# Two long cross layers: query first, values and late keys behind the first scores, another order of steps beside a value unit

**Trace summary.** How to read it: one execution, slowest core, us unless ns; L and a number is a source line. 1 busy time by engine, 2 the same in 40 slices (tenths; PEclk the granted TensorE clock), 3 DMA queues, 4 the chain that set the end, 5 groups by cost and what they waited for, 6 DMA issues and landing times.

```text
span 1523.1 us, 34464 instructions
## 1 busy us (share of the span) xinstructions
PE 1445.4 (95%) x14200; PEld 1097.6 (72%) x14200; DVE 972.9 (64%) x1853; ACT 948.9 (62%) x1440; POOL 9.7 (1%) x22
## 2 busy tenths in 40 slices
PE   6899998899999999999998999999999999999889
PEld 5698987667777777777676976677776777777654
DVE  5612394588777777778875137777677776768632
ACT  3211242378787888888882117877778887778711
POOL 0000000000000000000000000000000000000000
PEclk9999999999999999999999999999999999999989
DMA  9586975483434355344404656333434343423346
GB/s 391 226 365 240 343 242 205 187 293 123 160 122 160 122 197 187 135 152 171 146 9 194 251 202 225 125 143 122 146 122 147 122 146 122 146 86 116 150 202 262
DMA packets 59339, 274.44 MB, mean 180 GB/s; under 512 B 6960, under 2 KB 7216, under 8 KB 52400
## 3 DMA queue, kind: packets, MB, share of 16 engines
q1 hardware_dynamic: 59184, 272.24, 48.8%
HBM read 163.03 MB, written 6.42 MB: 111 GB/s over the span
## 4 chain that ended last, share of the span: by engine, by line
PE 79%; DVE 8%; ACT 5%; issue 5%; DMA 2%; SPq 1%; POOL 0%; DVEq 0%; POOLq 0%; ACTq 0%
PE T L958 15%; PE O L981 9%; PE S L733 8%; PE S L944 8%; PE O L958 8%; PE T L916 6%; PE T L929 5%; PE O L916 3%; PE O L1332 3%; PE O L733 2%; ACT sc L1424 2%; PE S L1053 2%; DVE sc L1911 2%; PE O L929 2%; PE O L1124 1%
## 5 line engine op out<-in xcount | busy, mean ns | idle before, releaser
L1911 DVE CUSTOM_DVE_ANT_0 sc<-S,mask_bias,small 128x896 f32<-128x896 f32 x336 | 377.6, 1149 | 35.2 <-PE S L944 35.1
L1424 ACT ACTIVATE sc<-sc,small 128x1792 f32<-128x1792 f32 x168 | 300.1, 1787 | 2.7 <-DVE small L1911 1.0
L1410 ACT ACTIVATE pT<-T 128x512 f32<-128x512 f32 x365 | 212.2, 599 | 84.4 <-PE T L958 84.2
L958 PE MATMUL T<-consts,sc 128*128 128x128 f32 x1558 | 235.1, 281 | 2.6 <-ACT sc L1424 1.6
L981 PEld LDWEIGHTS O<-pT,arena 128*32 128x32 f32 x6272 | 164.8, 110 | 74.8 <-issue 72.3
L958 PEld LDWEIGHTS T<-consts,sc 128*128 128x128 f32 x1558 | 169.8, 141 | 60.1 <-issue 39.1
L981 PE MATMUL O<-pT,arena 128*32 128x128 f32 x6272 | 194.4, 274 | 8.9 <-ACT pT L1410 8.9
L944 PE MATMUL S<-keys,q 64*128 64x512 f32 (+1 forms) x896 | 151.0, 414 | 10.0 <-DVE small L1911 9.7
L1877 DVE COPY pT<-T 128x512 f32<-128x512 f32 x152 | 104.9, 690 | 71.6 <-PE T L958 70.6
L1410 ACT ACTIVATE pT<-O 128x512 f32<-128x512 f32 x195 | 116.7, 598 | 50.0 <-PE O L958 49.9
L916 PE MATMUL T<-ctx_in,packs 128*128 128x448 f32 x316 | 131.7, 541 | 1.1 <-issue 1.1
(11 more groups left out here) (402 smaller groups left out, 1754.4 us busy)
## 6 DMA issues: line engine op xcount, KB each, us to landing
keys<-keys_hl SPq DMA_DIRECT2D x224, 448.0 KB, 4.4
ctx_in<-in_ctx_cols SPq DMA_DIRECT2D x46, 896.0 KB, 5.4
wide<-in_ctx_rows SPq DMA_DIRECT2D x14, 896.0 KB, 4.8
wide<-in_up_L0f SPq DMA_DIRECT2D x8, 1408.0 KB, 8.7
sc<-in_ctx_cols SPq DMA_DIRECT2D x10, 896.0 KB, 6.1
wide<-in_up_L2f SPq DMA_DIRECT2D x8, 1024.0 KB, 7.0
wide<-in_down_L2f SPq DMA_DIRECT2D x8, 1024.0 KB, 5.5
wide<-in_up_L3f SPq DMA_DIRECT2D x4, 2048.0 KB, 8.7
```

The costliest lines, as they stand in the source:

```text
L958: last = nc.tensor.transpose(ring(plan, u)[:, t * P:(t + 1) * P], weights_of(2 * m + i)[:, b * P:(b + 1) * P], ident)
L1410: nc.scalar.activation(pT2[:, g * BANK:(g + 1) * BANK], ring(plan, u), ACT.Copy).then_inc(s["t_act"], 1)
L1424: nc.scalar.activation(weights_of(n), weights_of(n), ACT.Exp, bias=n_best[c % 2][:, h:h + 1], scale=-1.0, accum_out=l_new[c % 2][:, h:h + ...
L1911: V.tensor_tensor_reduce(weights_of(n)[:, i * HC:(i + 1) * HC], S4f[:, n % 2 * 2 * BANK:n % 2 * 2 * BANK + HC], mask_bias[:, i * HC:(i + 1 ...
```

**Timings so far.**

| what | value |
|---|---|
| time, median of 3 | 1523.8 us |
| profiled execution: time, span | 1524.85 us, 1523.1 us |
| TensorE (PE) busy | 1445.4 us, 95% |
| VectorE (DVE) busy | 972.9 us, 64% |
| ScalarE (ACT) busy | 948.9 us, 62% |
| share of the chain that ended last: PE, DVE, ACT | 79%, 8%, 5% |
| copies of keys: 224 of 448 KB, issue to landing | 4.4 us median |

**Task.**

```
# L2x (L3x: no biases, another mask)
q = split(Q @ Wq.T + bq);  k = split(K @ Wk.T + bk);  v = split(V @ Wv.T + bv)    # K = V = ctx_1024
scores = einsum('bhqd,bhkd->bhqk', q, k) / sqrt(16)
scores = where(mask == 0, -inf, scores)
out = einsum('bhqk,bhkd->bhqd', softmax(scores), v)
x = x + merge(out) @ Wo.T + bo
```

**Patch.** In the opening of L2x and L3x the product for the query comes before the key units, its transposes go to two banks (one taken by VectorE, one through ScalarE), and the second half of them is made ready only in pair 0. In L3x the four value units of the first chunk, which stood ahead of the first scores, stand behind the two halves of the first scores; the four key units of the second half of the heads, which stood there, go into the first pairs (two units in each of pairs 0 to 3 instead of one). In L2x no value unit of the first chunk is left and the key units stay behind the scores. In pairs with a value unit the order becomes: next scores, turn 0, turn 1, value unit, turns 2 to 5. The multiplication waits for the last turn only ahead of the matmuls that read it. Of L2x's values six units of chunk 0 (four before) and three of chunks 2 and 3 (two before) are computed ahead, four units more in all; 16 instead of 12 are computed in L0x, three of the additional ones kept in a free part of sc. The load of L2x's first values is issued ahead of L1f, the next layer's weights after the first keys.

```diff
-KEPT = {"L2x": [4, 0, 2, 2, 7, 2, 7], "L3x": [0] * 7}
+KEPT = {"L2x": [6, 0, 3, 3, 7, 2, 7], "L3x": [0] * 7}
-LATE = [(0, 2), (0, 3), (6, 5), (6, 6)]
+LATE = [(0, 4), (0, 5), (6, 5), (6, 6)]
-PASSING = [(c, b) for c, b in HELD if b < 2]
+PASSED = [4, 0, 3, 3, 2, 2, 2]
+PASSING = [(c, b) for c, b in HELD if b < PASSED[c]]
...
     def keys_of(self, m):
         c, j = divmod(m, NP)
-        return ("K", c + 1, *KEY_STEPS[j]) if c + 1 < NC else None
+        if c + 1 == NC:
+            return []
+        if c == 0 and self.pending:
+            units = self.pending + [("K", 1, *step) for step in KEY_STEPS]
+            return units[2 * j:2 * j + 2] if j < 4 else units[4 + j:5 + j]
+        return [("K", c + 1, *KEY_STEPS[j])]
...
 # sync engine, L0x: loads of later chunks
-                                if half == 0 and held_so_far:
+                                if held_so_far:
                                     sp.wait_ge(s["held_ready"], held_so_far)
...
 # TensorE, multiply
-                    pe.wait_ge(s["t_act"], plan.emptied(("T", m, TURNS - 1)))
+                    pe.wait_ge(s["t_act"], plan.emptied(("T", m, TURNS - 2)))
                     for t in range(2 * TB):
                         i, b = divmod(t, TB)
+                        if t == 4 * (TURNS - 1):
+                            pe.wait_ge(s["t_act"], plan.emptied(("T", m, TURNS - 1)))
...
 # TensorE, opening and pairs
                 need(pe, "dve", f"{layer}.xT")
-                for nb in range(KEY_UNITS):
+                done("pe", product(O2[:, 1, 0:D], xT, wq), f"{layer}.q_ps")
+                for nb in range(2):
                     key_unit(0, 0, nb)
-                done("pe", product(O2[:, 1, 0:D], xT, wq), f"{layer}.q_ps")
                 need(pe, "dve", f"{layer}.q")
-                for half in range(2):
-                    last = transposes(S4[:, half], work[:, BANK * (half + 1):BANK * (half + 2)], 4)
-                done("pe", last, f"{layer}.qT_ps")
-                for b in plan.values:
-                    value_unit(0, b)
-                need(pe, "dve", f"{layer}.q4")
+                for half, bank in enumerate((S4[:, 0], O2[:, 1])):
+                    done("pe", transposes(bank, work[:, BANK * (half + 1):BANK * (half + 2)], 4), f"{layer}.qT_ps{half}")
+                for nb in range(2, KEY_UNITS):
+                    key_unit(0, 0, nb)
+                need(pe, "dve", f"{layer}.q40")
                 for half in range(2):
                     scores(0, half)
-                    for nb in (2 * half, 2 * half + 1):
-                        key_unit(0, 1, nb)
+                    for kind, *of in plan.opening[half]:
+                        (value_unit if kind == "V" else key_unit)(*of)

                 for m in range(PAIRS):
-                    turn(m, 0)
-                    if m + 1 < PAIRS:
+                    if plan.values_of(m):
                         scores(m + 1, 0)
-                    turn(m, 1)
-                    turn(m, 2)
-                    if plan.values_of(m):
+                        turn(m, 0)
+                        turn(m, 1)
                         value_unit(*plan.values_of(m)[1:])
-                    for g in range(3, 6):
+                    else:
+                        turn(m, 0)
+                        if m + 1 < PAIRS:
+                            scores(m + 1, 0)
+                        turn(m, 1)
+                    for g in range(2, 6):
                         turn(m, g)
...
-                    if plan.keys_of(m):
-                        key_unit(*plan.keys_of(m)[1:])
+                    for u in plan.keys_of(m):
+                        key_unit(*u[1:])
                     multiply(m)
```

More of the change, by code:

```diff
@@ L114, in stage_lists @@
         elif layer in ("L2x", "L3x"):
-            add(layer, pe=["q_ps", "qT_ps"], dve=["q", "q4"])
+            add(layer, pe=["q_ps", "qT_ps0", "qT_ps1"], dve=["q", "q40", "q41"], act=["qT1"])
             if layer == "L3x":
@@ L162, in __init__ @@
         self.values = range(self.kept[0] + DIRECT[layer], VALUE_UNITS)
-        units = [("K", 0, 0, nb) for nb in range(KEY_UNITS)] + [("V", 0, b) for b in self.values]
-        units += [("K", 0, 1, nb) for nb in range(KEY_UNITS)]
+        second = [("K", 0, 1, nb) for nb in range(KEY_UNITS)]
+        following = [("V", 0, b) for b in self.values] or second
+        self.opening = [following[0:2], following[2:]]
+        self.pending = second if self.values else []
+        units = [("K", 0, 0, nb) for nb in range(KEY_UNITS)] + following
         for m in range(PAIRS):
-            units += [("T", m, g) for g in range(3)] + [self.values_of(m)] + [("T", m, g) for g in range(3, TURNS)]
+            at = 2 if self.values_of(m) else 3
+            units += [("T", m, g) for g in range(at)] + [self.values_of(m)] + [("T", m, g) for g in range(at, TURNS)]
             if quad_turned(m) is not None:
                 units.append(("O", quad_turned(m)))
-            units.append(self.keys_of(m))
+            units += self.keys_of(m)
         units.append(("O", PAIRS // 2 - 1))
@@ L195 @@
 HELD = [(c, b) for c in range(NC) for b in range(KEPT["L2x"][c])]
-PASSING = [(c, b) for c, b in HELD if b < 2]
-AFTER = [(c, b) for c, b in HELD if b >= 2 and (c, b) not in LATE]
-SPOTS = [u for u in HELD if u not in LATE]
+PASSED = [4, 0, 3, 3, 2, 2, 2]
+PASSING = [(c, b) for c, b in HELD if b < PASSED[c]]
+AFTER = [(c, b) for c, b in HELD if (c, b) not in PASSING + LATE]
+BESIDE = [u for u in PASSING if u[1] >= 2]
+SPOTS = [u for u in HELD if u not in LATE + BESIDE]
 FIRST_OUT = PASSING + AFTER[0:5]
@@ L433, in held @@
                 return held_b[:, n] if n < 2 else held_c[:, n - 2]
+            if of in BESIDE:
+                n = BESIDE.index(of)
+                return sc[:, 2, n * 2 * D:(n + 1) * 2 * D] if n < 3 else pT2[:, H * P + (n - 3) * 2 * D:H * P + (n - 2) * 2 * D]
             n = SPOTS.index(of)
@@ L500, in load_quantised, with load_held @@
                     sp.dma_start(fb[:, b, 2048:4096], a[f"fc{b + 1}_scales"]).then_inc(L[layer]["q_in"], 16)
+            def load_held(layer, c):
+                s, plan = L[layer], PLANS[layer]
+                n, units = HELD.index((c, 0)), plan.kept[c]
+                sp.wait_ge(L["L0x"]["held_out"], 16 * len(FIRST_OUT))
+                sp.wait_ge(L["L0x"]["after_out"], 16 * len(AFTER[5:]))
+                sp.wait_ge(L["L0x"]["late_out"], 16 * len(LATE))
+                if c >= 2:
+                    sp.wait_ge(s["pv_done"], NP * (c - 1))
+                sp.dma_start(vv[:, c % 2, 0:2 * units, :].rearrange("p (u t) d -> p u (t d)", t=2),
+                             held_out[:, n:n + units]).then_inc(s["held_in"], 16)
             def dump(units, done):
@@ L581, in _ @@
                         load_ctx(s[f"ctx_in{half}"], half, half)
+                    load_mask(0)
                     if prev:
                         need(sp, "dve", f"{prev}.end")
[L584 to L600, removed]
                     def load_keys(c, hf, half):
@@ L624, in _ @@
                             if plan.kept[c]:
-                                load_held(c)
+                                load_held(layer, c)
                         load_keys(c, 0, 0)
                         load_keys(c, 0, 1)
+                        if c == 0 and i + 1 < len(layers):
+                            load_pack(layers[i + 1])
                         load_next_ctx(c, 0)
@@ L687, in _ @@
                     (load_first if layers[i + 1] in FF else load_quantised)(layers[i + 1])
+                    if layers[i + 1] == "L1f":
+                        load_held("L2x", 0)
                 if i + 2 < len(layers) and layers[i + 1] not in ("L1x", "L2x", "L3x") and layers[i + 2] != "L3f":
@@ L937, in scores @@
                         pe.wait_ge(s[f"keys_in{j // (NP // 2)}{half}"], KEY_COPIES * 16 * (c + 1))
+                    if m == NP // 2:
+                        need(pe, "dve", f"{layer}.q41")
                     if m or half:
@@ L970, in multiply @@
                                 pe.wait_ge(s["held_in"], 16 * sum(1 for k in plan.kept[0:c + 1] if k))
-                            if plan.kept[c] < VALUE_UNITS:
+                            if plan.kept[c] < VALUE_UNITS and (c or plan.values):
                                 pe.wait_ge(s["t_act"], plan.emptied(("V", c, VALUE_UNITS - 1)))
-                    if m % 2 == 0 and m:
+                    if m == 0:
+                        need(pe, "act", f"{layer}.qT1")
+                    elif m % 2 == 0:
                         pe.wait_ge(s["o_taken"], m // 2)
                     pe.wait_ge(s["t_dve"], plan.emptied(("T", m, 4)))
-                    pe.wait_ge(s["t_act"], plan.emptied(("T", m, TURNS - 1)))
+                    pe.wait_ge(s["t_act"], plan.emptied(("T", m, TURNS - 2)))
                     for t in range(2 * TB):
                         i, b = divmod(t, TB)
+                        if t == 4 * (TURNS - 1):
```

(60 more changed lines are left out.)

**Effect.** Run time stayed within half a per cent, up by 0.17%.

| | before | after |
|---|---|---|
| time, median of 20 runs | 1524.47 us (1521.21 to 1527.20) | 1526.34 us (1524.05 to 1529.21) |
| ratio, 95% interval | | 1.0017 (1.0011 to 1.0023) |
| span of the profiled execution | 1523.1 us | 1525.9 us |

The account below looks back on a forecast made before the run. The prediction took TensorE to bound the kernel where the change acts, busy for 95% of the span. Losses in both openings and L0x against gains in L2x's pairs and the order summed to minus 3.7 us: 1520.3 us, range 1515 to 1527.

Parts of the forecast that it names:

- The opening of L3x: Start of L3x, query first: 4 to 5 us of idle TensorE against some 3 us before; plus 1.5 us.
- The forecast's own other count: Start of L3x: first transposes start 3 us earlier, but four key units, 6.3 us, move into the pairs.
- The opening of L2x: Start of L2x: two value units vanish into the same wait for key copies; no gain, plus 0.3 us.
- The end of L0x: Four value units now computed in L0x, two more behind the matmuls that hold the load at 25.14; plus 2 us.
- The two value units out of the pairs of L2x: Pairs of L2x: two value units leave, 1.89 us each, partly overlapped by the next transposes; minus 3.5 us.
- The order of steps: 48 pairs keeping a value unit do next scores first: perhaps 0.1 us a pair, fewer VectorE waits; minus 4 us.
- the way to 1528 us: Pairs: scores reached before VectorE empties their banks, reordering costs 0.1 us each, losses remain; slower by over 0.2%: chance 0.19.

**Why the prediction was wrong.**

The kernel became 0.17% slower (ratio 1.0017, 1.0011 to 1.0023) where 3.7 us of gain, 0.24%, had been forecast (taken off 1523.8 us this is 1520.1 us; the forecast wrote 1520.3 us). The main cause: in L3x the value units (each projects 256 rows of the context for the values) were put behind the first scores, so that nothing filled the wait for the copies of the keys. TensorE idled 4.49 us there, ran slowly behind it, and had four key units (448 rows each) left to do in the first pairs of heads. With the value units put back ahead of the first scores and the key units behind these, nothing else touched, L3x took 548.45 us instead of 553.19 us and the kernel ran in 0.9975 (0.9965 to 0.9985) of the time before: faster. That this is about the gain that had been forecast is chance, since other terms missed too.

The step that failed is the price of a wait that nothing fills. The forecast put the openings of L3x and L2x at plus 1.8 us together, and they cost 7.9 us; and it put L0f, which waits for its weights behind the new stores, at nothing, where it cost 3.5 us. Term by term:

- **The opening of L3x, forecast at plus 1.5 us, cost 4.1 us.** The wait was seen and sized rightly (4 to 5 us). The step that failed is its price. The 1.5 us are what is left of the 4 to 5 us when some 3 us of idle time in the old opening are taken off. The forecast's own other count, transposes 3 us sooner against 6.3 us of key units moved into the pairs, gives 3.3 us, and the two did not agree. Measured, the first transposes came 2.2 us sooner and the first four pairs took 6.3 us more. Counted the other way, over the first chunk TensorE idled 7.1 us instead of 4.2 us and needed 1.3 us more for the same matmuls, because of the pace behind the wait: the first value unit took 3.16 us instead of 1.89 us. The forecast had no term for that pace. With the wait filled by idle matmuls of the right length the units were at full pace, but the first chunk was only 0.7 us shorter: TensorE then waited 0.81 us for the second half of the keys.
- **The opening of L2x, forecast at plus 0.3 us, cost 3.8 us.** Its two value units were computed in an earlier layer instead; that they vanish into a wait was right, but the wait is not free: 4.84 us idle, then a key unit at 3.35 us instead of 1.67 us, 2.3 us in all up to the first transposes, where two value units less had to be done. Another 1.5 us come in the second pair (9.47 us instead of 7.98 us), where VectorE now makes the second half of the queries ready ahead of the scores; the forecast had no such term, and no run undid it alone. Filling the wait did not help L2x (516.14 us against 515.68 us): the copies of the keys then held it one pair later. With two value units computed in the opening again, ahead of the scores, chunk 0 was 2.15 us shorter although it did more.
- **L0f had no term, and cost 3.5 us.** The forecast followed the early values to the end of L0x and forgot their stores: 1 MB more in the queue ahead of the weights of the next layer that waits for DMA. The weights left at 72.45 us instead of 67.67 us (2.2 us of it from the later end of L0x), and TensorE waited 5.34 us for them instead of 2.57 us. With the numbers of early values put back, L0f took 71.78 us (75.89 us with them, 72.41 us before the change). With the stores put behind the first weights, L0f started 3.8 us sooner but waited again at 100 us for later weights and took 75.41 us.
- **The end of L0x, forecast at plus 2 us, came at plus 2.2 us, but on another path.** The forecast took the load that left at 25.14 us to be held up by slow matmuls ahead of it. That load left earlier, at 24.16 us: the matmuls ahead of it ran at a granted clock of 1.00 instead of 0.54. Other loads left later: the one into the buffer of the first chunk at 18.99 us instead of 14.02 us, the last at 30.03 us instead of 28.59 us. The agreement of the number is in part luck: L0x took 42.8 to 45.4 us in six executions with 16 early units, and 42.8 and 42.5 us in two with 12.
- **The two value units out of the pairs of L2x were right:** forecast minus 3.5 us; the two pairs went from 10.10 to 8.41 and from 10.08 to 8.42 us, minus 3.35 us.
- **The order of steps was right, and a little low:** forecast 0.1 us in each of 48 pairs and some waits, minus 4 us, measured minus 5.3 us. With the old order put back alone, L3x took 4.4 us and L2x 0.9 us more, and the kernel had the ratio 1.0055 (1.0038 to 1.0072). So the way to 1528 us that the forecast named, an order that gives nothing back, came near the measured time for a wrong reason.
- **Not in the forecast:** minus 0.5 us in the last chunk of each layer, which no run took apart (in L2x the multiplication waits 0.3 us instead of 4.5 us there, the transposes wait 5.0 us instead of 0.7 us), and minus 0.6 us in L2a, which is not shown to be an effect of the change: L2a took 20.45 us before it and 19.8 to 20.7 us in the executions after it.

Added up from the profiled executions: L3x opening plus 4.1, L2x opening plus 3.8, L0f plus 3.5, L0x plus 2.2, against minus 5.3 for the order, minus 3.4 for the value units, minus 0.9 for the last chunks and minus 1.3 outside these four layers, makes plus 2.7 us, and the spans differ by 2.8 us. What the early values cost or gain on the whole stays open: with their numbers put back as well (and values ahead of the scores in both openings) the kernel ran in 0.9967 (0.9955 to 0.9980), which overlaps with 0.9975. The query first and the late half of the queries were not undone in any run either; with the values ahead again in L3x, the first transposes came 1.7 us sooner than before the change and the second pair took 1.35 us more.

**What to carry to other kernels.**

Work that stands ahead of a step that waits for a DMA is free up to the length of that wait; moved behind it, or computed elsewhere, it leaves a hole and costs its time in its new place (here four key units, 6.3 us in the pairs, for transposes 2.2 us sooner). So before moving a unit, ask which wait it filled, and price a hole on TensorE by its length and by the slower units behind it. When results are computed earlier and stored, follow the stores through the queue to the next layer whose weights stand behind them. When two ways of counting the same term differ by a factor of two, as here 1.5 and 3.3 us, the term isn't understood.

**What the runs showed of the hardware.**

- A wait of 4.5 to 4.8 us on TensorE between busy stretches was followed by units at the lower of the two clock levels, 1.2 GHz: a key unit in 3.35 us instead of 1.67 us, a granted clock of 0.72 as the mean of the next 9 us. With matmuls of the identity in the wait the clock was 1.00 and the unit took 1.77 us, with the DMA engines as busy (share 0.98 against 0.94). The Trainium skill, "TensorE: Matmul & The Clock Gate", section "HAM oscillation — how this bites in real kernels", describes such a wait for DMA after which the next tile starts at the lower clock; the trace agrees. What it cost the kernel was small, 0.7 us in L3x and nothing that could be won back in L2x: at full pace TensorE waited for the next copies of the keys instead (0.81 and 1.36 us at the second scores).
- The order with one more change between scores and transposes on TensorE takes about 0.1 us more: with the same matmuls in a pair, 10.09 us against 9.99 us and 9.65 us against 9.55 us, the same in the pairs of all chunks that do not wait. The value unit stands one turn later in that order as well; which of the two takes the time isn't shown.
- Pairs in which TensorE does not wait repeat to 0.02 us between executions, while L0x, where the DMA engines are busy nearly all the time (share 0.88 to 1.03 between 8 and 40 us), took 42.8 to 45.4 us with the same code: a small change is better read from the pairs than from the median.
